# Two fused adapter layers on one core: lora factors transposed from a spread copy, the index computed first, other buffers and another order for the gating stretch

## What was changed

- lora_A is copied by ScalarE to a layout with r outermost, and TensorE transposes it in 16 pieces; before, 64 matmuls with 32 columns. VectorE's low part of it becomes eight operations.
- The whole index is computed in front of the first tile's results.
- The mix uses pairs 0, 1 and 2 in turns from the ninth tile on.
- Four w_gate buffers in place of two, with the sums put in other places.
- The first adapter's rows are split between gating steps; the second adapter's first four rows are loaded and split ahead of the turned gate products.
- Smaller: an early one-element Copy on ScalarE, a memset moved ahead, merged semaphores.

```diff
-MIX_PAIR = (1, 0, 1, 0, 1, 0, 1, 0, 2, 1, 0, 2, 1, 0, 1, 2)
+MIX_PAIR = (1, 0, 1, 0, 1, 0, 1, 0, 1, 2, 0, 1, 2, 0, 1, 2)
+NGATE = 4
...
-                pe.wait_ge(lora_loaded, 16)
-                turned = lora_a_nat.rearrange("p (q r) -> p r q", r=R)
-                for h in range(2):
-                    picked = ident[0:E * KC, 0:E * KC].rearrange("p (e k) -> p k e", e=E)[:, 4 * h:4 * h + 4]
-                    for r in range(R):
-                        mm = pe.matmul(pair[3][:, h * H:(h + 1) * H].rearrange("p (n r) -> p r n", r=R)[:, r],
-                                       turned[:, r], picked, start=True, stop=True)
-                mm.then_inc(lora_turned, 1)
+                pe.wait_ge(lora_ready, 1)
+                by_chunk = ident[0:E * KC, 0:E * KC].rearrange("p (e k) -> p k e", e=E)
+                for r in range(R):
+                    mm = pe.transpose(pair[3][:, r * E * KC:(r + 1) * E * KC], lora_spread[:, r * P:(r + 1) * P], by_chunk)
+                mm.then_inc(factors_turned, 1)
...
+                    if t == FACTORS_AT - 2:
+                        act.wait_ge(factors_loaded, 32)
+                        act.activation(lora_spread.rearrange("p (r q) -> p r q", r=R),
+                                       lora_a_nat.rearrange("p (q r) -> p r q", r=R), ACT.Copy).then_inc(lora_ready, 1)
...
-                        low(ag[:, 1, :, 0:ER], ps8[3], WGT_SCALE, ag[:, 0, :, 0:ER]).then_inc(ag_low, 1)
+                        placed = pair[3][:, :].rearrange("p (r k e) -> p e k r", r=R, k=KC)
+                        for e in range(E):
+                            cols = slice(e * R, (e + 1) * R)
+                            ins = low(ag[:, 1, :, cols], placed[:, e], WGT_SCALE, ag[:, 0, :, cols])
+                        ins.then_inc(ag_low, 1)
...
             def mix(t):
                 elif s == 0:
-                    pe.wait_ge(index_ready, 1)
+                    pe.wait_ge(index_ready, INDEX_ALL)
...
             def sum_gate(p):
-                if p + 2 < NPIECE_G:
-                    load_gate(p + 2)
+                if p + NGATE < NPIECE_G:
+                    load_gate(p + NGATE)
...
-            for n in range(NT):
-                tmp_part(n)
-                if n in (6, 10, 14):
-                    gate_sqrt((n - 6) // 4)
-                if n % 2 == 1:
-                    sum_gate(n // 2)
-            act.wait_ge(lora_b_loaded, 16)
-            high(lb[:, 0, :], lora_b_nat, WGT_SCALE).then_inc(ag_high, 1)
-            sum_gate(8)
...
-            sum_gate(9)
+            rank0_part(1)
+            tmp_part(0)
+            rank0_part(2)
+            tmp_part(1)
+            rank0_part(3)
+            tmp_part(2)
+            tmp_part(3)
+            for o in range(4):
+                store_w(o, o)
+            gate_sqrt(0)
+            tmp_part(4)
+            sum_gate(0)
...
+            gate_sqrt(3)
+            for p in range(7, 11):
+                sum_gate(p)
             act.wait_ge(gap_ready, 1)
             act.activation(row[:, 5, :], row[:, 4, :], ACT.Exp).then_inc(gate_exp, 1)
-            for o in range(4):
-                store_w(o, o)
-            for p in range(13, NPIECE_G):
+            for p in range(11, NPIECE_G):
                 sum_gate(p)
...
+            prep_part(1, 2)
+            act.wait_ge(gate_summed, NPIECE_G)
+            for i in range(2):
+                act.wait_ge(tmpw_transposed, i + 1)
+                high(tmpw_t[:, 0, i * D:(i + 1) * D], pair[2][:, :], 1.0).then_inc(tmpw_high, 1)
...
             v.wait_ge(small_loaded, 80)
-            for quarter in range(3):
-                gate_moments(quarter)
-                gate_logits(quarter)
+            for o in range(4):
+                low_w(o, o)
+            gate_moments(0)
+            gate_logits(0)
+            gate_moments(1)
+            low_w(4, 0)
+            low_w(5, 1)
+            gate_logits(1)
+            gate_moments(2)
+            low_w(6, 2)
+            low_w(7, 3)
+            gate_logits(2)
+            gate_moments(3)
...
-            gate_moments(3)
-            low_w(0, 0)
...
-            for o in range(1, 4):
-                low_w(o, o)
             v.wait_ge(gate_exp, 1)
...
+            prep_low(1, 2)
+            for i in range(2):
+                v.wait_ge(tmpw_high, i + 1)
...
             residual(2, 0, pair[3])
-            low_w(6, 2)
             low_x1(1)
-            low_w(7, 3)
             low_x1(2)
             residual(3, 1, pair[1])
-            prep_low(1, 2)
             low_x1(3)
             prep_low(1, 3)
```

More of the change, by code:

```diff
@@ L137, in build_program @@
         lora_a_nat = view(region_q, 56, [P * R], F32)[0:E * KC]
+        lora_spread = view(region_w, 40, [R * P], F32)[0:E * KC]
         lora_b_nat = x1_nat[1]
@@ L150, in build_program @@
                    view(region_q, 48, [PIECE], F32), view(region_q, 8, [PIECE], F32), view(region_q, 40, [PIECE], F32)]
-        stat_gate = [view(region_w, 64 + 5 * i, [PIECE_G], F32) for i in range(2)]
+        stat_gate = [view(region, kb, [PIECE_G], F32)
+                     for region, kb in ((region_w, 64), (region_w, 69), (region_q, 48), (region_q, 53))]
         wq_gate = [view(region_q, 16, [D], F32), view(region_q, 0, [D], F32)]
@@ L219, in q_bank @@
             return bank16((6, 7, 6 if isinstance(ic, int) and ic < 2 else 4)[kind])
-        ix_ps = pair[1]
+        ix_ps = pair[0]
         def bank16(i):
@@ L228, in build_program @@
         small_loaded = sem("small_loaded")
-        gw1_loaded = sem("gw1_loaded")
-        lora_loaded = sem("lora_loaded")
-        lora_turned = sem("lora_turned")
+        factors_loaded = sem("factors_loaded")
+        lora_ready = sem("lora_ready")
         cond_ids_loaded = sem("cond_ids_loaded")
-        lora_b_loaded = sem("lora_b_loaded")
         w_loaded = [sem(f"w_loaded{i}") for i in range(4)]
@@ L237, in build_program @@
         cond_first = [sem(f"cond_first{i}") for i in range(2)]
-        x_loaded = [sem(f"x_loaded{i}") for i in range(2)]
+        x_loaded = mix_loaded[0:2]
         consts_ready = sem("consts_ready")
@@ L243, in build_program @@
         index_ready = sem("index_ready")
-        gw1_transposed = sem("gw1_transposed")
+        factors_turned = sem("factors_turned")
         ag_high = sem("ag_high")
@@ L277, in build_program @@
         stat_done_a = sem("stat_done_a")
-        gate_loaded = [sem(f"gate_loaded{i}") for i in range(2)]
+        gate_loaded = [sem(f"gate_loaded{i}") for i in range(NGATE)]
         gate_summed = sem("gate_summed")
@@ L463, in _ @@
                 if t == 1:
-                    sp.dma_start(gw1_nat[0:GH, :], gw1).then_inc(gw1_loaded, 16)
+                    sp.dma_start(gw1_nat[0:GH, :], gw1).then_inc(factors_loaded, 16)
                 if t == 4:
-                    sp.dma_start(lora_a_nat, lora_a.rearrange("e (k q) r -> (e k) (q r)", q=P)).then_inc(lora_loaded, 16)
+                    sp.dma_start(lora_a_nat, lora_a.rearrange("e (k q) r -> (e k) (q r)", q=P)).then_inc(factors_loaded, 16)
                 if t in (9, 11):
                     load_w0(6 + (t - 9) // 2)
-            sp.dma_start(lora_b_nat, lora_b.rearrange("e r o -> (e r) o")).then_inc(lora_b_loaded, 16)
+            sp.dma_start(lora_b_nat, lora_b.rearrange("e r o -> (e r) o")).then_inc(factors_loaded, 16)
             sp.wait_ge(index_ready, INDEX_ALL)
@@ L499, in layer0 @@
                             load_w(w1_rows[ds(row_i + (4 * s + q) * P, P), :], NPREP0 + 4 * t + q, q)
+            used = field(sp, F_USED, 0, NADP)
+            row_1 = field(sp, F_ADP, 1, NADP - 1) * D
+            with sp.If(used > 1):
+                for q in range(4):
+                    load_w(w1_rows[ds(row_1 + q * P, P), :], NPREP0 + 8 + q, q)
             for t in range(2, 4):
@@ L506, in _ @@
             with sp.If(used > 1):
-                for t in range(2, 4):
-                    for q in range(4):
-                        load_w(w1_rows[ds(row_1 + (4 * t - 8 + q) * P, P), :], NPREP0 + 4 * t + q, q)
+                for q in range(4):
+                    load_w(w1_rows[ds(row_1 + (4 + q) * P, P), :], NPREP0 + 12 + q, q)
             with sp.Fori(2, 6) as i:
@@ L614, in _ @@
             pool.memset(ident16[:, :], 0.0).then_inc(consts_ready, 1)
+            pool.memset(cond_bd, 0.0).then_inc(consts_ready, 1)
             pool.wait_ge(consts_ready, 5)
@@ L707, in turn_factors @@
                 pe.wait_ge(w_low, 6)
-                pe.wait_ge(gw1_loaded, 16)
+                pe.wait_ge(factors_loaded, 32)
                 for k in range(KC):
@@ L720, in turn_factors @@
-                mm.then_inc(lora_turned, 1)
-            pe.wait_ge(consts_ready, 7)
-            prep_w0(0)
-            pe.wait_ge(index_sorted, 1)
-            ix_sum(pair[0][0:1, 0:NB], ix_part, ix_onehot)
-            ix_sum(pair[0][0:1, NB:2 * NB], ix_rank, ident[0:NB, 0:NB]).then_inc(index_sum, 1)
-            prep_w0(1)
+                mm.then_inc(factors_turned, 1)
```

(187 more changed lines are left out.)

5 lines of the change are left out of this document (removed).

## The computation

```
x: (32, 64, 1024) f32;  cond ids: 32 of 0..15;  adapter ids: 32 of 3..7
y     = einsum('bct,bcd->bdt', x, cond_weights[cond])        # the mix, 64x64 a sequence
h     = relu(layernorm(y @ gw1.T + gb1) * gamma + beta)      # 32 channels
gates = h @ gw2.T + gb2;  top 2 of 8, softmax, experts over capacity dropped -> w
tmp   = einsum('ni,eir->enr', y, lora_A) * w                 # 8 experts x 16
x     = x + y @ weight.T + einsum('enr,ero->no', tmp, lora_B) / 16
z     = x[b] @ L1_cond_weight[adapter[b]].T                  # 1024 x 1024 a sequence
x     = x + bitlinear(bitlinear(z, w_gate) * bitlinear(z, w_up), w_down)
bitlinear: weights rounded to -1, 0, 1 by their mean absolute value; inner width 2752
```

## The kernel as it stood

| | |
|---|---|
| median of 3 runs | 1390.11 us (1389.62 to 1390.72) |
| profiled execution | 1387.54 us |
| its span | 1385.8 us |
| PE busy | 1338.5 us (97%) |
| DVE busy | 720.4 us (52%) |
| ACT busy | 395.9 us (29%) |
| DMA | 310.69 MB, mean 224 GB/s |

### Its profile

One profiled execution on the slowest core, in us unless ns is written; L12 is line 12 of the kernel. 1 busy time (PEld: TensorE's weight loads), 2 busy tenths in 40 slices (PEclk: granted clock), 3 DMA queues, 4 the chain that ended last, 5 costly groups with the idle time before them and its releaser, 6 DMA issues.

```text
span 1385.8 us, 24456 instructions
## 1 busy us (share of the span) xinstructions
PE 1338.5 (97%) x8928; PEld 861.8 (62%) x8929; DVE 720.4 (52%) x1152; ACT 395.9 (29%) x457; POOL 158.0 (11%) x113
## 2 busy tenths in 40 slices
PE   6999689999999999999999999999999999999998
PEld 5984344444444455555544788854888844888843
DVE  4367455511255556888855355573455572455521
ACT  3245433300111146888830011120111110111100
POOL 4100000000111000000000022320133310122310
PEclk9799899999999999999999999999999999999999
DMA  9368599985998957999965643353634455543354
GB/s 319 127 194 290 180 405 418 374 197 125 298 235 257 238 181 252 358 361 350 318 249 185 221 160 142 138 214 136 225 143 159 148 192 184 209 158 140 128 215 144
DMA packets 166276, 310.69 MB, mean 224 GB/s; under 512 B 91042, under 2 KB 123106, under 8 KB 158338
## 3 DMA queue, kind: packets, MB, share of 16 engines
q1 hardware_dynamic: 147506, 242.77, 52.7%
q10 hardware_dynamic: 14352, 44.03, 8.7%
q0 software_dynamic: 4352, 23.01, 4.9%
HBM read 220.78 MB, written 68.03 MB: 208 GB/s over the span
## 4 chain that ended last, share of the span: by engine, by line
PE 78%; DMA 9%; DVE 4%; issue 4%; ACT 2%; SPq 1%; POOL 1%; ACTq 1%; POOLq 0%; DVEq 0%
PE pair L1005 26%; PE pair L1042 17%; PE pair L878 13%; PE pair L934 9%; DMA region_q<-in_L_cond_weight 5%; PE pair L792 4%; PE pair L924 2%; PE pair L741 2%; DMA region_w<-in_L_ffn_w_gate 2%; PE pair L685 2%; DVE region_q L1391 2%; PE pair L718 1%; ACT region_q L1074 1%; PE pair L752 1%; PE pair L799 1%
## 5 line engine op out<-in xcount | busy, mean ns | idle before, releaser
L1005 PE MATMUL pair<-act_t,region_q 128*128 128x256 f16 x3696 | 404.1, 273 | 0.9 <-issue 0.9
L1005 PEld LDWEIGHTS pair<-act_t,region_q 128*128 128x128 f16 x3696 | 361.6, 98 | 43.6 <-issue 1.2
L1042 PE MATMUL pair<-region_q,region_w 128*128 128x512 f16 x1232 | 267.1, 379 | 1.0 <-DMA region_q<-wb_scratch 0.6
L1042 PEld LDWEIGHTS pair<-region_q,region_w 128*128 128x128 f16 x1232 | 120.2, 98 | 146.7 <-POOL region_w L670 1.8
L878 PE MATMUL pair<-region_w,act_t 128*128 x816 | 178.9, 379 | 0.0
L670 POOL TENSOR_TENSOR region_w<-region_q,region_w 128x1792 f32 (+1 forms) x33 | 118.4, 3589 | 523.7 <-ACT region_w L1293 523.7
L792 PE MATMUL pair<-region_w,act_t 128*128 128x512 f16 x768 | 171.7, 381 | 0.0
L934 PE MATMUL pair<-act_t,region_q 128*128 128x512 f16 x704 | 155.5, 379 | 0.0
L878 PEld LDWEIGHTS pair<-region_w,act_t 128*128 x816 | 79.8, 98 | 92.7
L1299 ACT ACTIVATE region_q<-pair 128x512 f32<-128x512 f32 x33 | 19.7, 597 | 399.6 <-PE pair L1005 399.6
L792 PEld LDWEIGHTS pair<-region_w,act_t 128*128 (+1 forms) x768 | 75.4, 98 | 87.5 <-issue 1.3
(11 more groups left out here) (187 smaller groups left out, 1036.4 us busy)
## 6 DMA issues: line engine op xcount, KB each, us to landing
region_q<-wa_scratch SPq DMA_DIRECT2D x33, 1792.0 KB, 7.3
region_q<-wb_scratch SPq DMA_DIRECT2D x28, 1408.0 KB, 6.0
region_q<-in_L_cond_weight SPq DMA_DIRECT2D x40, 512.0 KB, 9.2
w1s_scratch<-region_q ACTq DMA_DIRECT2D x40, 512.0 KB, 7.9
wa_scratch<-region_q SPq DMA_DIRECT2D x22, 896.0 KB, 6.4
region_w<-in_L_ffn_w_gate ACTq DMA_DIRECT2D x17, 640.0 KB, 4.8
wb_scratch<-region_q SPq DMA_DIRECT2D x11, 896.0 KB, 4.2
region_q<-in_L_ffn_w_gate SPq DMA_DIRECT2D x19, 512.0 KB, 5.7
```

Of the source, the lines that this page charges most:

```text
L1005: mm = pe.matmul(bank(s_bank, b)[:, (1 - h) * HALF:(2 - h) * HALF], ring_a[s][:, h, o_a, k], moving[a], start=(opens and h == 1 and k == 0 ...
L1042: mm = pe.matmul(bank(s_bank, b), iop[:, a, p, o_a, tp * P:(tp + 1) * P], ring_b[r][:, p], start=(opens and p == 0 and a == 0), stop=(not ...
```

## A guess before measuring

TensorE, busy nearly throughout behind the first 200 us, was to carry savings made in front to the end. Savings of 12 + 2 + 9 + 5 = 28 us gave 1362 us, between 1350 and 1375.

## On the chip

Run time went down by 2.4%.

| | before | after |
|---|---|---|
| median | 1390.21 us (4 runs) | 1356.84 us (4 runs, 1356.05 to 1357.98) |
| ratio | | 0.9761, 95% interval 0.9744 to 0.9778 |
| profiled execution | 1387.54 us | 1357.98 us |
| its span | 1385.8 us | 1356.0 us |
| PE busy | 1338.5 us | 1321.9 us |

The ratio is worth 33.2 us of 1390 (30.9 to 35.6). The two profiled executions stand 29.6 us apart, because that of before was 2.7 us under its median and that of after 1.1 us over.

The account below looks back on a forecast made before the run.

Parts of the forecast that it names:

- The sum: Whole kernel: 12 us (lora_A turn), 2 (before the gate), 9 (gating), 5 (residual) add to 28 us saved.
- The turn: Turning lora_A on TensorE: sixteen transposes, at most 1.8 us, replace small matmuls holding it 14.11 us; 12 us saved.
- the clock of 0.62: TensorE's clock share during the old lora_A matmuls, quoted as the lower level, 1.2 GHz, for most of it.
- feared as 3 us: In the mix: ScalarE's lora_A re-layout and VectorE's eight subtractions cost some 3 us, partly hidden by a third PSUM pair.
- The front of the gate: Before the gate TensorE stands still 3.1 us of 12; moving the index and a third PSUM pair return 2 us.
- delay the second mix tile: Early mix: the index in front delays the second mix by a microsecond or two, left inside the rounding.
- The gating stretch: TensorE's 9.2 us wait before the first lora product: four w_gate buffers and earlier splits give 9 us back.
- The residual's waits: Waits for the residual, 8.1 us in five pieces, from late x rows and splits between them; 5 us back.
- The rival that ended slower: ScalarE's crowded loads delay scaling the turned gate products 35 us more; end near 1397 us; slower given 0.03.

## Afterwards

### Why the prediction was right, and which terms were off

The forecast was 1362 us (1350 to 1375); 1356.84 us was measured. Direction and range held. The sum was 28 us where 33.2 us came (30.9 to 35.6).

**The main cause.** Two things carry 25 of the 33 us. The cheaper turn of lora_A (16 transposes from a copy with r outermost): alone on the kernel before it gives 15.4 us (0.9889). Four buffers for the w_gate pieces in place of two: added to that, in the old order of work, they give 10.0 us more (0.9817), with an uncertainty of some 4 us. The remaining 7.8 us (0.9817 to 0.9761), as uncertain, belong together to the new order of the gating stretch, the index in front and the even sequence of PSUM pairs. Taken out of the full change, the turn costs 13.3 us and two of the four buffers 15.7 us.

**Where the lead arises, by the traces.** It is 16.5 us at the first gate product, where the forecast had 14 (12 for the turn, 2 for the front). Up to the first lora product it grows by 3.5 us, where the forecast had 9, and behind that by 9.8 us, where it had 5. So behind the gate the sum is nearly right, 13.3 us against 14, because two wrong sizes cancel; that part is luck.

**The turn: predicted 12 us, too small.** The turn itself went from 14.18 to 2.11 us, 12.1 us, as forecast (the sixteen transposes took 2.1 us and not at most 1.8). What was left out is the stretch behind it. In the kernel before, seven mix tiles after the turn took 15.69 us, 2.24 us each; after, four took 7.41 us, 1.85 us each. Seven times 0.39 is 2.7 us. The forecast quoted the clock of 0.62 and gave it no price. It also called the small matmuls 64: the program has 32, which the trace shows twice each, as it does the eight matmuls of a mix tile (x16), while eight transposes show as x8. Changing matmuls for transposes therefore halves the records on top of halving the number of instructions. VectorE's eight small pieces and ScalarE's copy were feared as 3 us. The copy took 3.7 us of ScalarE, but with the turn alone changed TensorE's waits for the mix results grew only from 4.8 to 5.5 us.

**The front of the gate: predicted 2 us, neither confirmed nor refuted.** The forecast spoke of a third PSUM pair as new; the kernel before used pair 2 for three tiles already. What changed is the even turn. With the old sequence put back into the changed kernel, 1362.03 us were measured (0.9793, 4.4 us more, with an uncertainty as large), of which 1.1 us are waits that the sequence explains. The index (the adapters' order), computed whole in front, was not tried by itself. The forecast had it delay the second mix tile by a microsecond or two; that tile began at 14.89 us against 19.46 before, but most of this lead went again in a wait of 3.7 us for rows of w0, the layer's weight. All parts of the front together brought the gate products 0.7 to 3.3 us ahead of the kernel with the turn alone: they began at 58.58, 60.61 and 61.15 us in three kernels with this front, against 61.84.

**The gating stretch: predicted 9 us, the right mechanism and the wrong place.** ScalarE's waits for w_gate pieces fell from 16.6 to 3.6 us, as forecast. The size was read from TensorE's one wait of 9.2 us ahead of the first lora product, and in the full change 6.7 us of that wait are still there. The buffers gave their 10.0 us, in the old order, in two places: the first main products began at 88.90 us against 92.49 with two buffers, since ScalarE copied the last gate products out of PSUM sooner (0.4 us of this was there at the first gate product), and the wait ahead of the lora product fell from 9.3 to 4.8 us, together 8.1 us. In the full change two buffers fewer cost 15.7 us.

**The residual's waits: predicted 5 us, and not to be added to the 9.** TensorE's waits until VectorE has added a tile's residual fell from 8.1 to 3.3 us. With the second adapter's first four rows back at their old place, the wait ahead of the first lora product went from 6.7 us to none, the waits for the residual rose from 3.3 to 9.9 us, and the kernel took 1357.27 us (0.9744, not distinguishable). So this move only shifted a wait ahead of the lora product. The forecast added the two terms as if both could be had. What the whole new order and front add to the turn and the four buffers, the 7.8 us, does show behind the first lora product: the kernel with only these two parts reached it 2.0 us ahead of the kernel after and the fifth tile 5.9 us behind it, with 7.5 us of waits for the residual. Which of the moves does this is open.

**The rival that ended slower.** It had ScalarE's eighteen w_gate sums and twelve adapter rows hold up the scaling of the turned gate products by 35 us. The crowding is there, as the wait of 6.7 us that goes when four of the rows go back, and is smaller than the waits that went.

**The clock.** The granted clock in the kernel before, and how busy TensorE and its weight loads were (length, busy us of PE, PEld, DVE, ACT, POOL, then PEclk, DMA share, GB/s):

```profile
38.00:40.00 2.00, 2.00 (x11) 2.00 (x10) 0.82 (x2) 0.00 (x0) 2.00 (x1) 0.88 1.04 387
40.00:45.00 5.00, 5.00 (x25) 5.00 (x24) 0.00 (x0) 0.00 (x0) 0.52 (x1) 0.50 0.23 76
...
50.00:53.00 3.00, 3.00 (x15) 2.94 (x15) 1.23 (x1) 1.02 (x1) 0.00 (x0) 0.50 0.00 0
53.00:56.00 3.00, 3.00 (x16) 3.00 (x16) 0.38 (x1) 1.08 (x2) 0.00 (x0) 0.50 0.23 48
```

The clock fell to the lower of its two levels (1.2 GHz) while the small lora matmuls ran, though the profile calls TensorE busy all through, and stayed there over the first mix tiles. In the changed kernel with the old turn put back it fell at the same place. The Trainium skill, page "TensorE: Matmul & The Clock Gate", Part 1, says that the clock has two levels, follows how busy the array has been of late, and is lowered by idleness. The rows above agree on the two levels, but show the fall with PE drawn as 100% busy.

**What a wait costs beyond its length.** Behind its wait of 6.7 us the kernel after ran at the lower clock for a while (same columns):

```profile
128.00:136.00 8.00, 7.08 (x26) 3.74 (x26) 2.40 (x3) 1.02 (x1) 0.00 (x0) 0.70 0.00 0
```

The first six matmuls of the lora product took 2.74 us behind this wait, as they did behind the 9.2 us of the kernel before, and 1.47 us in the kernel with the four rows back, where no wait stood there. Up to the next tile's transposes TensorE was busy for 7.1 us in the kernel after and 4.9 us in that one: the wait cost some 2 us more than its 6.7. Here TensorE stood idle before its clock fell.

### What to carry to other kernels

A stretch of tiny matmuls has a price twice: its own length, and the slower clock of what follows; price both. Where an in-order engine stands behind loads of several microseconds, count its waits for them over the whole stretch, since each also holds the work queued behind it, and try more buffers before a new order: here they gave 10 us (give or take 4) with the order left as it was. Add to a wait what the lower clock behind it costs. Two waits in a row on one path are not two gains until a run has taken one away and the other has stayed as it was.

### What the runs showed of the hardware

**The pace of small strided matmuls hardly depends on the clock.** The turn in the kernel before, split where the clock begins to fall (length, busy us of PE and PEld, PEclk, DMA share, GB/s, instructions of that line only):

```profile
36.40:38.00 1.60, 1.60 (x8) 1.60 (x8) 1.00 1.05 400
38.00:50.50 12.50, 12.50 (x58) 12.39 (x57) 0.56 0.26 92
```

Eight in 1.60 us are 200 ns each at the full clock, and 12.50 us for 58 are 216 ns each at little more than half of it. Halving the clock hardly changed the pace, where a mix tile's weight loads went from 192 ns to 333. What sets the pace was not tried; the weight loads were drawn as busy for 12.39 of the 12.50 us. Weight loads of the kernel before and then of the kernel after, with their mean ns:

```profile
L718 PEld LDWEIGHTS pair<-ident,region_q 64*128 64x128 f32 x64 | 14.0, 308 | 0.0
```

```profile
L721 PEld LDWEIGHTS pair<-ident,region_w 64*128 64x128 f32 x16 | 1.9, 154 | 0.0
```

Both load 64x128 f32. The first reads elements 64 bytes apart, the second reads neighbours: 308 against 154 ns. The first ran mostly at the lower clock and the second at the full one, but the clock is not the reason: the first eight loads of the old turn, all at the full clock, took 290 to 310 ns, and the sixteen of the new one 134 to 157. What else differs is that the first belong to matmuls and the second to transposes, so the stride alone is not shown to be the cause. The Trainium skill, page "SBUF — State Buffer", section "Door 1: The DMA port swizzle", says that reads which step to a new 16-byte line each time pay for it. The 290 to 310 ns agree with that.

**The clock may fall where nothing of the change touches it.** In four kernels with the new turn the clock in 38 to 42 us was 1.00 (the turn alone, the turn with four buffers, the kernel after, and that kernel with the four rows of the second adapter back); in two others it was 0.57 (the old sequence of pairs put back) and 0.72 (two buffers put back). These are one profile each. The fall may account for part of the 4.4 us that the old sequence cost and of the 15.7 us that two buffers cost; no run was made to settle it.
